# A decoder block on eight cores: queries and keys go to their stacked layout by matrix product, or by way of DRAM

### Which function is being tuned?

```python
x = x + _L0_attn_ref(_layernorm(x), Wq, Wk, Wv, Wo)              # causal, 16 heads of 16, no bias
x = x + _L0_xattn_ref(_layernorm(x), ctx, mask, mask, side, ...) # keys kp = ctx @ Wk.T + bk, values vp = kp @ Wv.T + bv
x = x + _L0_ffn_ref(_layernorm(x), w_gate, w_up, w_down)         # ternary weights, 8-bit rows, inner width 1024
# x (32, 128, 256) float32; first attention: q @ k.T / sqrt(16)
# second: logits = (q @ Wq.T + bq) / sqrt(16) @ kp.T + side (one 128x128 bias per sequence), softmax, @ vp, @ Wo.T + bo
```

### What does the change do?

Second-attention queries of all batches, and first-attention queries and keys of batches 2 and 3, are no longer picked: SyncE stores their parts in DRAM and loads them into the stack, eight loads for each block. The factor SCALE leaves the pick matrix and is applied to the keys as they are evicted. The three FFN weight loads are issued by ScalarE after its step `exps(0, 1, 1)`. The step lists of all engines are reordered; PE's is shown up to the cross units, SyncE's in full.

```diff
+STACKED = {"q1": (2, 3), "k1": (2, 3), "q2": (0, 1, 2, 3)}
...
+        scratch = {n: nc.dram_tensor("parts_" + n, (B, 2, D, T), F16).ap() for n in ("q1", "k1", "q2")}
...
         @block.sync
+            def stack_parts(b, *names):
+                for n in names:
+                    sp.wait_ge({"q1": q_lo, "k1": k_lo, "q2": q2_lo}[n], b + 1)
+                    sp.dma_start(scratch[n][b].rearrange("s (k p) t -> p (s k) t", p=P),
+                                 part[n][:, :, :, b * T:(b + 1) * T].rearrange("p s k t -> p (s k) t")).then_inc(parts_stored[n], 16)
+                for n in names:
+                    sp.wait_ge(parts_stored[n], 16 * (STACKED[n].index(b) + 1))
+                    stacked, which = stack["cross" if n == "q2" else "self"], (1 if n == "k1" else 0)
+                    for half in range(H2):
+                        for slot, s in enumerate(PART_OF_SLOT[n[0]]):
+                            base = half * R + slot * DH
+                            rows = scratch[n][b, s].rearrange("(h a d) t -> a d h t", a=H2, h=H8)[half]
+                            sp.dma_start(stacked[base:base + DH, which, :, b * T:(b + 1) * T], rows).then_inc(stacks_in[n][b], 16)
...
-            for n in FFN:
-                sp.dma_start(ffn_raw[n][:, :], a[n]).then_inc(ffn_in[n], 16)
...
+            load_weight("wo1")
+            load_weight("wq2")
+            load_output_bias()
+            load_weight("wo2")
+            stack_parts(2, "q1", "k1")
+            swap_bias()
+            stack_parts(3, "q1", "k1")
+            stack_cross_keys()
+            stack_parts(0, "q2")
+            stack_parts(1, "q2")
+            stack_parts(2, "q2")
+            stack_parts(3, "q2")
...
         @block.tensor
+            def stacked(n, b):
+                if b in STACKED[n]:
+                    pe.wait_ge(stacks_in[n][b], H2 * 4 * 16)
+                else:
+                    picks_out(pe, n, b)
...
             plain_scores(0, 0)
+            plain_scores(0, 1)
             turn_rows(1)
-            plain_scores(0, 1)
+            cross_keys(0)
+            turn_rows(2)
             keys(1)
-            cross_keys(0)
-            picks("k1", 1)
-            self_values(1)
             queries(1)
             turn_max(0)
-            cross_keys(1)
-            turn_rows(2)
+            keys(2)
+            queries(2)
+            turn_rows(3)
             picks("q1", 1)
             turned_scores(0, 0)
+            self_values(1)
+            picks("k1", 1)
+            queries(3)
+            keys(3)
+            plain_scores(1, 0)
+            turned_scores(0, 1)
             self_values(2)
-            plain_scores(1, 0)
-            queries(2)
-            keys(2)
             plain_scores(1, 1)
-            turned_scores(0, 1)
-            turn_rows(3)
             weighted_values(0, 0)
+            cross_keys(1)
             turn_max(1)
-            queries(3)
-            picks("q1", 2)
+            self_values(3)
+            weighted_values(0, 1)
             turned_scores(1, 0)
-            weighted_values(0, 1)
-            picks("k1", 2)
-            keys(3)
+            plain_scores(2, 0)
...
         @block.scalar
+            def load_ffn():
+                for n in FFN:
+                    act.dma_start(ffn_raw[n][:, :], a[n]).then_inc(ffn_in[n], 16)
...
-                nc.scalar.copy(parts_of("k1", 0, b), per_tile(columns("k", b))).then_inc(k_hi, 1)
+                nc.scalar.activation(parts_of("k1", 0, b), per_tile(columns("k", b)), ACT.Copy, scale=SCALE).then_inc(k_hi, 1)
...
             exps(0, 1, 1)
+            load_ffn()
...
 def constants():
-                    pick[r * R + (d * H2 + half) * 2 + jj, :, jj * H2 + half, d] = SCALE, 1
+                    pick[r * R + (jj * H2 + half) * DH + d, :, jj * H2 + half, d] = 1
```

More of the change, by code:

```diff
@@ L221, in build @@
         k2_stored, k2_in, out_done = sem("k2_stored"), sem("k2_in"), sem("out_done")
+        parts_stored = {n: sem("stored_" + n) for n in ("q1", "k1", "q2")}
+        stacks_in = {n: {b: sem(f"stack_{n}_{b}") for b in STACKED[n]} for n in STACKED}
+        bias_scaled = sem("bias_scaled")
         nm_set, ones_set, const_set, filler_set, heads_ready, ident_ready = sem("nm_set"), sem("ones_set"), sem("const_set"), sem("filler_set"), sem("heads_ready"), sem("ident_ready")
@@ L225, in build @@
         q_hi, q_lo, k_hi, k_lo, v_hi, v_lo = sem("q_hi"), sem("q_lo"), sem("k_hi"), sem("k_lo"), sem("v_hi"), sem("v_lo")
-        pick_ps = {n: sem("pick_ps_" + n) for n in ("q1", "k1", "q2")}
-        pick_act, pick_dve = {n: sem("pick_act_" + n) for n in ("q1", "k1", "q2")}, {n: sem("pick_dve_" + n) for n in ("q1", "k1", "q2")}
+        pick_ps = {n: sem("pick_ps_" + n) for n in ("q1", "k1")}
+        pick_act, pick_dve = {n: sem("pick_act_" + n) for n in ("q1", "k1")}, {n: sem("pick_dve_" + n) for n in ("q1", "k1")}
         k2_ps, k2_full, k2_hi, k2_lo = sem("k2_ps"), sem("k2_full"), sem("k2_hi"), sem("k2_lo")
@@ L256, in picked @@
         def picked(n, b, r):
-            name, which = ("cross" if n == "q2" else "self"), (1 if n == "k1" else 0)
-            return stack[name][:, which, :, b * T:(b + 1) * T].rearrange("p (k r j) t -> p r j k t", k=KT, r=2)[:, r]
+            return stack["self"][:, 1 if n == "k1" else 0, :, b * T:(b + 1) * T].rearrange("p (k r j) t -> p r j k t", k=KT, r=2)[:, r]
         def picked_bank(ap):
@@ L401, in _, with stack_cross_keys, swap_bias, load_weight @@
         def _(sp):
+            def stack_parts(b, *names):
[11 more added lines that the diff above has]
+                            sp.dma_start(stacked[base:base + DH, which, :, b * T:(b + 1) * T], rows).then_inc(stacks_in[n][b], 16)
+            def stack_cross_keys():
+                sp.wait_ge(k2_lo, KT)
+                for s in range(2):
+                    sp.dma_start(scratch_k2[s].rearrange("(k p) t -> p k t", p=P), part["k2"][:, s, :, :]).then_inc(k2_stored, 16)
+                sp.wait_ge(k2_stored, 16 * 2)
+                for half in range(H2):
+                    for slot, s in enumerate(PART_OF_SLOT["k"]):
+                        base = half * R + slot * DH
+                        rows = scratch_k2[s].rearrange("(d a h) t -> a d h t", a=H2, h=H8)[half]
+                        sp.dma_start(stack["cross"][base:base + DH, 1, :, :], rows).then_inc(k2_in, 16)
+            def swap_bias():
+                sp.wait_ge(posn_ready, 1)
+                for i in range(2):
+                    sp.dma_start(pos_sw[i * R:(i + 1) * R, :, :], pos_n[(1 - i) * R:(2 - i) * R, :, :]).then_inc(possw_in, 16)
+            def load_weight(n):
+                sp.dma_start(w[n][:, :, :], a[n]).then_inc(w_in[n], 16)
+            def load_output_bias():
+                sp.dma_start(bias_q[:, :], a["bq"]).then_inc(out_bias_in, 16)
+                sp.dma_start(bias_o[:, :], a["bo"].partition_broadcast(P)).then_inc(out_bias_in, 16)
             sp.dma_start(x[:, 0, :], a["x"][:, 0, :]).then_inc(x_in[0], 16)
@@ L786, in _ @@
+            weighted_values(0, 1)
             turned_scores(1, 0)
-            weighted_values(0, 1)
-            picks("k1", 2)
-            keys(3)
+            plain_scores(2, 0)
             turn_y(0)
             turned_scores(1, 1)
-            plain_scores(2, 0)
+            plain_scores(2, 1)
             project(0)
             weighted_values(1, 0)
-            picks("q1", 3)
+            turn_max(2)
             cross_values(0)
-            plain_scores(2, 1)
-            cross_values(1)
@@ L799, in _ @@
[L799 to L803, removed]
             turned_scores(2, 0)
             plain_scores(3, 0)
+            turn_query_rows(0)
+            weighted_values(1, 1)
+            turned_scores(2, 1)
+            plain_scores(3, 1)
+            cross_queries(0)
             turn_y(1)
[L807 to L810, removed]
@@ L811, in _ @@
             weighted_values(2, 0)
-            sum_sizes(1)
             turn_max(3)
             project(1)
-            picks("q2", 0)
+            weighted_values(2, 1)
             turned_scores(3, 0)
-            weighted_values(2, 1)
+            cross_values(1)
+            turn_y(2)
+            turned_scores(3, 1)
+            turn_query_rows(1)
+            project(2)
+            cross_queries(1)
+            sum_sizes(0)
+            weighted_values(3, 0)
             plain_scores(4, 0)
-            turn_query_rows(1)
@@ L820, in _ @@
-            turned_scores(3, 1)
+            turn_query_rows(2)
+            weighted_values(3, 1)
             plain_scores(4, 1)
-            cross_queries(1)
-            turn_y(2)
-            weighted_values(3, 0)
+            cross_queries(2)
+            sum_sizes(1)
+            turn_y(3)
             turn_max(4)
-            project(2)
-            picks("q2", 1)
+            project(3)
             turned_scores(4, 0)
             plain_scores(5, 0)
-            weighted_values(3, 1)
@@ L831, in _ @@
-            turn_query_rows(2)
```

(272 more changed lines are left out.)

148 lines of the change are left out of this document (54 added, 94 removed), and 28 rows, old and new, of the table USES.

### What does the profiler show before the change?

How to read it: one execution, slowest core, us unless ns; L and a number is a source line. 1 busy time by engine, 2 the same in 40 slices (tenths; PEclk the granted TensorE clock), 3 DMA queues, 4 the chain that set the end, 5 groups by cost and what they waited for, 6 DMA issues and landing times.

```text
span 120.2 us, 3396 instructions; the slowest of 8 cores (118.8 to 120.2 us)
## 1 busy us (share of the span) xinstructions
PE 105.8 (88%) x1228; PEld 74.2 (62%) x1232; DVE 86.9 (72%) x233; ACT 92.6 (77%) x197; POOL 68.8 (57%) x90
## 2 busy tenths in 40 slices
PE   5797999999999989997999999999989959868581
PEld 1274747688778758874867777776666625434460
DVE  3318884086887977798888786788888998867851
ACT  4026186855698959989799988889799988899960
POOL 5221012095779396869559869848786855140641
PEclk9999999999999999999999999999999996899999
DMA  2979786699943399600000000000000000000022
GB/s 50 181 156 375 224 108 165 176 208 323 384 177 108 83 175 136 85 8 0 0 0 8 0 5 0 0 0 5 5 0 5 0 0 0 0 5 0 0 83 92
DMA packets 5439, 10.01 MB, mean 83 GB/s; under 512 B 1456, under 2 KB 3248, under 8 KB 4912
## 3 DMA queue, kind: packets, MB, share of 16 engines
q1 hardware_dynamic: 5136, 9.74, 32.4%
q10 hardware_dynamic: 288, 0.07, 0.3%
HBM read 8.63 MB, written 1.05 MB: 80 GB/s over the span
## 4 chain that ended last, share of the span: by engine, by line
PE 50%; DVE 22%; issue 8%; ACT 8%; POOL 6%; DMA 3%; ACTq 0%; POOLq 0%; DVEq 0%
PE bank L473 8%; PE bank L677 5%; DVE neg_max L1314 4%; PE pair L516 4%; PE pair L562 4%; PE bank L497 3%; PE bank L526 3%; DMA x<-in_x 3%; PE pair L620 2%; PE pair L629 2%; PE bank L667 2%; PE pair L590 2%; DVE y_sum L1332 2%; PE pair L603 2%; PE pair L633 2%
## 5 line engine op out<-in xcount | busy, mean ns | idle before, releaser
L1666 POOL TENSOR_TENSOR p_lo<-p_full 128x512 f16<-128x512 f32 x32 | 33.6, 1067 | 11.9 <-ACT p_full L958 11.8
L1314 DVE TENSOR_REDUCE neg_max<-pair 128x8 f32<-128x1024 f32 x16 | 19.5, 1220 | 7.4 <-PE pair L590 7.3
L958 ACT ACTIVATE p_full<-pair 128x512 f32<-128x512 f32 x32 | 18.4, 608 | 2.3 <-PE pair L633 2.3
L1676 POOL TENSOR_TENSOR row_rstd<-row_ve,minus_half 128x1 f32<-128x1 f32 x8 | 5.1, 643 | 10.1 <-DVE row_ve L1355 10.0
L1625 POOL TENSOR_TENSOR rstd<-ve,minus_half 128x1 f32<-128x1 f32 x4 | 2.3, 580 | 13.1 <-DVE ve L1259 13.1
L677 PE MATMUL bank<-wo,yt 128*128 128x256 f32 x32 | 9.4, 421 | 0.0
L1672 POOL TENSOR_TENSOR y<-y_sum,l_inv 128x128 f32<-128x128 f32 x14 | 6.3, 450 | 4.6 <-DVE l_inv L1333 4.4
L473 PE MATMUL bank<-h_t,wq 128*128 128x128 f32 x64 | 8.8, 280 | 0.0
L932 ACT CAST stack_self<-pair 128x512 f16<-128x512 f32 x14 | 7.6, 594 | 1.4 <-PE pair L516 1.4
L562 PE MATMUL pair<-bits 64*128 64x512 bf16 (+1 forms) x64 | 8.0, 325 | 0.6 <-issue 0.4
L1692 POOL TENSOR_TENSOR c<-c,gate 128x512 f32<-128x512 f32 x4 | 5.1, 1276 | 5.6 <-ACT c L1045 5.2
(11 more groups left out here) (189 smaller groups left out, 318.9 us busy)
## 6 DMA issues: line engine op xcount, KB each, us to landing
raw_gate<-in_gate SPq DMA_DIRECT2D x1, 1024.0 KB, 13.4
raw_up<-in_up SPq DMA_DIRECT2D x1, 1024.0 KB, 16.2
raw_down<-in_down SPq DMA_DIRECT2D x1, 1024.0 KB, 17.9
stack_cross<-parts_k SPq DMA_DIRECT2D x8, 128.0 KB, 5.0
wq<-in_wq SPq DMA_DIRECT2D x2, 256.0 KB, 7.9
wk<-in_wk SPq DMA_DIRECT2D x2, 256.0 KB, 7.2
wv<-in_wv SPq DMA_DIRECT2D x2, 256.0 KB, 7.7
ctx_t<-in_ctx_t SPq DMA_DIRECT2D x1, 512.0 KB, 8.6
```

What stands on the lines that cost most here:

```text
L958: nc.scalar.activation(p_full[i % NBUF][:, half * H4:(half + 1) * H4, :], per_head(bank[2 + half]), ACT.Exp).then_inc(exp_done, 1)
L1314: nc.vector.tensor_reduce(nm, pair[first][:, :, :].rearrange("p n (h t) -> p n h t", t=T), AXX, ALU.max, negate=True).then_inc(max_done, 1)
L1666: nc.gpsimd.tensor_tensor(p_lo[i % NBUF][:, own, :], p_full[i % NBUF][:, own, :], leads_of(i)[:, own, :], ALU.subtract).then_inc(pl_done, 1)
```

### How fast was the old version?

| | |
|---|---|
| median of 3 runs (lowest, highest) | 122.18 us (121.91, 124.11) |
| profiled execution, its own time | 122.0 us |
| its span, first to last instruction, slowest core | 120.2 us (cores: 118.8 to 120.2) |
| TensorE busy | 105.8 us, 88% |
| ScalarE busy | 92.6 us, 77% |
| VectorE busy | 86.9 us, 72% |
| GpSimd busy | 68.8 us, 57% |
| chain of waits, by engine | TensorE 50%, VectorE 22%, issue 8%, ScalarE 8%, GpSimd 6% |
| TensorE and ScalarE busy, 65 to 75 us | 9.71, 9.00 us |
| DMA packets, data | 5439, 10.01 MB |

### What was expected?

The prediction took TensorE to bound the overlapping attentions, with the tail after 95 us unchanged. From 122.2 us it took off 4.9 for picks and added 2.0 for waits, giving 119.3 us, range 116.5 to 123.8.

### Did it help?

Slower: a run takes 16.8% more time than it did.

| | before | after |
|---|---|---|
| median of the fresh runs | 123.15 us (4 runs) | 142.82 us (4 runs, 141.43 to 143.23) |
| profiled execution, its span | 122.0, 120.2 us | 141.43, 139.6 us |
| TensorE busy | 105.8 us | 105.1 us |
| ScalarE busy | 92.6 us | 85.4 us |
| mean granted clock of the cores | 0.986 to 1.000 | 0.909 to 0.936 |

The ratio to before is 1.168, interval 1.155 to 1.182: slower by 17%.

A forecast was written before the change was run, and what follows sets the result against it.

The forecast's parts named there:

- TensorE bounds the attention stages and 4.9 us of picks go: Where the attentions overlap: TensorE busy 9.8 us of 10, so dropping 64 of 96 pick matmuls saves 4.9 us.
- the full credit: Attention stages: if all eight picks lie on the path, the whole 4.9 us is gained, giving 117.3 us.
- ScalarE's relief: Pick evictions on ScalarE: 16 of 22 go, taking 9.5 us of its work away.
- The 16 us of batch 2 are just covered by 15 us of other work: Between queries(2) and plain_scores(2, 0): 16 us of store, loads and landing, just covered by TensorE's about 15 us of other work.
- Batch 3, the cross keys and the first cross queries follow on the same queue, 1 to 3 us of waits: Transfers after batch 2, on the same queue: expected to add 1 to 3 us of waits; the sum takes 2.0.
- The FFN weights share the DMA engines but have slack: FFN weights, issued by ScalarE near 35 us: tens of microseconds of slack, though sharing DMA engines with the stacks.
- The later cross queries are mostly hidden by the order: Later second-attention units: about 10 us each for about 12 us of transfer, mostly hidden by the step order.
- The strongest other way: stacks late by 8 us in sum, 125.3 us: Batches 2 and 3 and cross stacks each some 2 us late: 8 us idle TensorE against 4.9 saved; slower chance 0.22.
- The serial queue: In the strongest opposing case: one queue for the added stores and loads helps make stacks each some 2 us late.
- the small packets: In the strongest opposing case: transfers in small runs of 256 bytes help make stacks each some 2 us late.

### Why was the prediction wrong?

The prediction was 119.3 us, faster by 2.3%; the kernel takes 142.8 us and is slower by 17%. The main cause is that a single issue queue, SyncE's, serves store, round trip and loads for the queries and keys of batches 2 and 3, then the cross keys, then the first cross queries. This takes 54 us from the first store at 20.6 us, so the first score of the second attention (unit 4; units 0 to 3 are the first attention) starts at 74.9 us; before, it started at 54.1 us. From there to the end the two take about as long, 64.7 and 66.1 us. TensorE waits 20.8 us for stacks (11.1, 3.0 and 6.7 before units 2, 3 and 4), and with those waits taken away (the scores read stacks that were already there) and everything else left in place the kernel took 121.6 us, 0.997 of before.

Point by point:

- *TensorE bounds the attention stages and 4.9 us of picks go.* The bound was read rightly, but the full credit was not there, and the prediction had no term for the clock. TensorE's busy time fell by only 0.7 us, from 105.8 to 105.1, while from 75 to 85 us, after a wait, it worked at a mean clock of 0.69. Without any wait for a stack the kernel was no faster than before: 64 of 96 pick matmuls fewer brought 0.997 (0.994 to 1.001). There the cores that kept the full clock, 12 of 72, had spans of 115.9 to 117.3 us (median 116.6) against 118.2 to 120.9 us (median 119.3) before: 2.7 us of the 4.9. The metric is the slowest core, and the others lost this to a stretch at 1.2 GHz: in one execution the mean clock from 55 to 65 us was 0.66 to 0.83 on seven of eight cores, and TensorE was busy 104.3 us on one of these, against 101.0 us on the one that kept the clock. ScalarE's relief, forecast as 9.5 us, was 7.2 us busy; how much of the 2.7 us is its part was not separated, nor what the new order cost by itself.
- *The 16 us of batch 2 are just covered by 15 us of other work.* This missed twice. The first store was issued at 20.6 us, and TensorE started unit 2 at 44.0 us, 23.4 us later; TensorE had come to that step at about 32.8 us, when it ran out of other work, 12.2 us after the store. The 16 loads took 13.5 us to issue where 6.7 had been put. With the FFN loads cut to 64 KB each they took 8.6 us, so some 5 us of this are the FFN weights, in flight from 27.3 us on where the prediction had put about 35.
- *Batch 3, the cross keys and the first cross queries follow on the same queue, 1 to 3 us of waits.* This is the step that failed most. The prediction named the queue and gave the prices of an issue (0.42 us), a store (3.4 us) and a landing (5.0 us), but never summed them along the queue. With these prices, and the inner landings left out, two batches at 11.0 us, the bias swap at 0.8, the cross keys at 0.8 + 3.4 + 3.4 = 7.6 and the first queries at 0.4 + 3.4 + 3.4 + 5.0 = 12.2 us give 42.6 us. From the first store, measured at 20.6 us, that ends near 63 us, 9 us behind the 54.1 us at which the kernel before computes these scores; the prices were all at hand. Measured were 54.3 us, and 20.8 us of waits for the forecast 1 to 3.
- *The FFN weights share the DMA engines but have slack.* True of the weights, not of what they delay. With them cut to 64 KB each the queue's chain took 44.5 us for 54.3; issued 17 us later they only moved the long wait, from unit 2 (11.1 to 2.4 us) to unit 3 (3.0 to 15.9 us), and the time was 144.1 us. The Trainium skill, page "DMA: Bandwidth & Descriptors", section "Queues, rings and completion order", says that an SDMA engine takes turns between the queue rows it has work for; the trace agrees in that loads of 32 KB on SyncE's queue landed up to 12.6 us after issue while ScalarE's 3 MB were under way, against a median of 2.1 to 2.5 us for the query blocks.
- *The later cross queries are mostly hidden by the order.* This held: the wait before unit 7 was 0.9 us, and none over 0.9 us stood before units 5 and 6. It is the new order that hides them; in the step order of before the same queries, sent the same way, took 153.1 us, with four waits of 25.0 us in sum.
- *The strongest other way: stacks late by 8 us in sum, 125.3 us.* The serial queue was named rightly and its size was not: 20.8 us, in three waits. The other half of that sentence, the small packets, was not tested by itself.

What stays open: how much of the 44.5 us is the number of issues, how much their small packets and how much the four round trips in series. One block on an idle queue shows 2.0 us from the store's issue to the first load's, 4.45 us of issues and 2.8 of landing, but no run changed the number of issues or the size of the packets alone. Open, too, is where the other 2.2 us of the pick time went on the cores that kept the full clock.

### What carries over to other kernels?

When work moves from a compute engine to DMA, add up the whole queue that will carry it, in order, from the first moment its data exist to the first use of the last block, and compare that end with the time at which the kernel before reaches that use. Waits at the first blocks are not separate costs: with those before units 2 and 3 removed, 14 us of them, the kernel gained 2.4 us at most, because the end of the queue did not move. And do not credit saved TensorE time without a look at the clock: once the waits for stacks were gone, seven of eight cores still worked at 1.2 GHz for a stretch after some 2 us of short waits, and that took back what the picks had saved. The eighth had the same waits and kept its clock. To test a step order apart from its transfers, let the consumers read data that are already there and leave all traffic in place.

### What did the runs show of the hardware?

- To issue eight loads SyncE took 3.6 us at the least, and 7.7 us (9.5 us in another run) while 3 MB moved on ScalarE's queue: the issuing engine itself is held up, up to 2.7 us in one issue. The 3 MB are not the only cause: eight issues at 67.3 us, when they had long landed, took 6.0 us.
- From the issue of a 128 KB store to DRAM to the issue of the first load that waits for it went 2.0 us on an idle queue, 5.3 us behind the eight loads of the cross keys. The Trainium skill, page "DMA: Bandwidth & Descriptors", section "Anatomy of one DMA — SWDGE (gpsimd) path", puts the fixed part of a DMA issued by GpSimd at about 2.0 us, most of it the write receipt; these are stores of SyncE, and their 2.0 us, with the issue and the 128 KB in it, is close to that.
- A VectorE operation on 128 x 2 elements in SBUF took 4522 ns while GpSimd filled the FFN tiles, and 160 ns without the fill. Rows of the kernel with the FFN loads cut, first VectorE's bias scaling, then GpSimd's fills beside it:

```profile
15.52 4.52 DVE L1303 TENSOR_SCALAR bias_k<-bias_k 128x2 f32<-128x2 f32 x1
...
15.04 1.70 POOL L1734 MEMSET raw_gate<- 128x1920 f32 x1
16.68 1.70 POOL L1734 MEMSET raw_up<- 128x1920 f32 x1
18.32 1.70 POOL L1734 MEMSET raw_down<- 128x1920 f32 x1
```

  VectorE's small operation ends with the last fill, at 20.0 us, and not with the first. The Trainium skill, page "SBUF — State Buffer", section "SBUF: two separate sides", describes a port pair that GpSimd and, in some modes, VectorE lock for a whole instruction, while the other is blocked. The rows agree, though they do not show VectorE's mode, and they show that the loser did not get in between fills that follow one another.
- The clock fell with the waits: in the 11 us from 33 to 44 us with TensorE nearly idle the mean granted clock was 0.67, and it was 0.69 from 75 to 85 us, right after the wait of 6.7 us, with TensorE busy 9.55 us.
- Cores that run the same kernel differ in it. In the kernel without waits for stacks, cores 0 and 7 each had TensorE busy 1.28 us of the 3 from 55 to 58 us; core 0 was then granted 0.50 for 6 us and core 7 kept 1.00, and their spans were 119.6 and 116.7 us.
